# The last sequence in half sequences from dt_proj on, a place of its own for its result, and the bias as a two-row float32r product

## The chip, the cores and the metric

The kernel runs on the 8 cores of one Trainium2 chip. Each core has five engines that run their own instruction lists and meet through semaphores: TensorE (PE; its weight loads are shown as PEld), VectorE (DVE), ScalarE (ACT), GpSimd (POOL) and SyncE (SP, which here issues DMAs). An engine works through its list in the order in which it is written, and an instruction whose wait isn't fulfilled holds all behind it. The metric is the time on the device, in microseconds, of the slowest core.

## The reference, cut to what matters

32 sequences of 512 token ids; every core gets 4 of them, and there is no traffic between cores. Per sequence (T = 512 tokens, 256 features, 512 inner channels):

```python
h = weight[x] * keep_mask[x]                                # gather
n = layernorm(h)
u, res = split(n @ in_proj_w.T, [512, 256])                 # u: 512 channels, res: 256
u = causal_conv4(u) + conv_b                                # depthwise, 4 taps
gated = u * sigmoid(softplus(u @ dt_proj_w.T + dt_proj_b))
ys = scan(state * 0.9 + gated * 0.1)                        # along the tokens
h2 = h + ys @ out_proj_w.T + res
xq, xs = mx_quantize(layernorm(h2))                         # blocks of 32, fp6 grid
out = h2 + (xq * xs) @ wd.T + bias                          # wd: the same quantiser on the weight
```

## The kernel before, in words

**Tiling.** A sequence is 4 chunks of 128 tokens (C = 4), 4 tiles of 128 inner channels (M = 4) and 2 tiles of 128 features (KD = 2). Most products run as three float32r products: an operand a is split into a_hi (ScalarE's copy to float32r) and a_lo (a minus a_hi, by GpSimd or VectorE), and hi*hi, lo*hi and hi*lo are summed in one PSUM bank. A few products are plain float32: the last merge, the linear layer of sequences 2 and 3, and the bias rows.

**Steps of a sequence s.** TensorE: in_proj (u, into PSUM), then dt_proj (z: per channel tile m and contraction tile k, lines 1148, 1149 and 1154), out_proj (lines 1182, 1183, 1186; it stands ahead of the scan, since both are linear), merge (turns the scanned result back to tokens by the identity and adds the residual rows of in_proj, lines 1202 to 1204), a transposition of the quantised xd, and linear. ScalarE: the first tap of the convolution, u_hi, tanh on z in PSUM (sigmoid of softplus is written with a tanh, and the gate is (tanh + 3) * u), g_hi, normalise2 (n2), and copies of the transposed xd. VectorE: the other taps, the gate, the scan along the tokens (line 822), add_h (h2 = h + PSUM, line 831), the statistics, block_max, block_scale, inverse_scale, round_to_grid and dequantise (lines 859 to 886), and add_linear (line 899). GpSimd: gathers, u_lo, g_lo (line 352), the inverse root of the variance (lines 362 and 370), and some additions. SP loads weights and stores results.

**Order.** All lists are written out by hand, so that the sequences overlap: while TensorE is in dt_proj of sequence 3, VectorE, ScalarE and GpSimd quantise sequence 2. Behind dt_proj of sequence 3 TensorE has, in this order: linear(1); out_proj(3), which accumulates both feature tiles in psT; last_residual (24 float32r products of 256 columns); last_merge (8 float32 products); the transpositions of sequence 2's xd; its bias rows; its linear product; then the bias rows, transpositions and linear products of sequence 3, one chunk of 128 tokens at a time. The quantiser of sequence 3 runs in three parts (LAST_PARTS: chunks 0 and 1, chunk 2, chunk 3).

**The bias.** For sequences 0 and 1 GpSimd adds the bias to h2. For 2 and 3 TensorE puts it into the bank of the linear product: ones[1, 128] times bias[0:1, 256] in float32, once a chunk (line 1275).

**h2.** There are two places for h2, of sequences 0 and 2 and of sequences 1 and 3. So add_h of sequence 3 waits until sequence 1 is stored (`stored[1]`). Sequence 2's linear result is copied out of PSUM by ScalarE (copy_linear, line 581), and GpSimd adds it to h2 (add_copy, line 386); SP stores it half by half, ahead of the parts of sequence 3 on its queue.

Of the kernel before, what the change touches and what calls it, by code (L numbers as in the profile page):

```python
# [25 lines left out]
F32R = mybir.dt.float32r  # L26
# [6 lines left out]
P = 128  # L33
# [19 lines left out]
def lm_tower_kernel(nc, x, table, in_wT, small, dt_wT, out_wT, ffn_w, ffn_b, out):  # L53
# [14 lines left out]
    with ExitStack() as ctx:  # L68
# [22 lines left out]
        ones = sb("ones", [1, P])  # L91
# [35 lines left out]
        ow_stage = sb("ow_stage", [P, M, D])  # L127

# [44 lines left out]

        y_psum, scan_ready, merged, h2_ready = (
# [32 lines left out]

        def nth(s, part=None):

            return s + 1 + (part or 0)  # L210
# [8 lines left out]
        def linear_result(s, part=None):  # L219
# [3 lines left out]
            bank = (psO_tiles[:, 0], psO_tiles[:, 1], psZ[:, 0])[part].rearrange("p (c d) -> p c d", d=D)  # L223
# [7 lines left out]

        def turned_chunks(s, turn):
            return slice(turn, turn + 1) if s == LAST else half_span(turn)
# [7 lines left out]
        def xd_psum(s, turn):  # L241
            return psU if nth_turn(s, turn) % 2 else psT

        def part_of(s, turn):

            return [part for part, chunks in enumerate(LAST_PARTS) for _ in range(*chunks)][turn] if s == LAST else None
# [4 lines left out]
        def _(sp):  # L251
# [13 lines left out]
            def store(s, chunks=slice(0, C)):  # L265
                sp.dma_start(out_rows[s][:, chunks], h2[:, s % 2, chunks]).then_inc(stored[s % 2], 16)
# [18 lines left out]
        def _(pool):  # L285
# [8 lines left out]
            pool.memset(ones[:], 1.0).then_inc(const_ready, 1)  # L294
# [58 lines left out]


# [99 lines left out]
            split_g(3, 0)  # L454
            split_g(3, 1)
            split_g(3, 2)

            split_g(3, 3)
# [7 lines left out]
        def _(act):  # L466
# [88 lines left out]

            def normalise2(s, part=None):
# [3 lines left out]
                for c in range(C)[span(part)]:  # L560
                    ins = act.activation(n2[:, c, :], h2[:, s % 2, c, :], ACT.Identity, bias=nmr2[:, c:c + 1],
# [7 lines left out]
            def copy_xT(s, turn):  # L569
                t = slice(turned_chunks(s, turn).start * P, turned_chunks(s, turn).stop * P)  # L570
                act.wait_ge(xd_turned, turned_before(s, turn) + 1)
                act.activation(last_xT(s)[:, :, t], xd_psum(s, turn)[:, :, t], ACT.Copy).then_inc(xT_copied, 1)
# [102 lines left out]
            tanh(3, 0)  # L675
            tanh(3, 1)
            split_g(3, 0)
            tanh(3, 2)
            split_g(3, 1)
            normalise2(2)  # L680
            split_g(3, 2)
            tanh(3, 3)

            split_g(3, 3)
# [12 lines left out]

        @block.vector
        def _(dve):
# [118 lines left out]
            def scan(s, d):  # L818
                dve.wait_ge(y_psum[d], s + 1)
                if s > 0:  # L820
                    dve.wait_ge(merged[1], s)
# [599 lines left out]
```

## Time and profile before

| | us |
|---|---|
| median of 3 runs (lowest, highest) | 157.93 (157.61, 159.16) |
| the profiled execution | 157.74 |
| its span on the slowest core (core 4) | 155.9 |
| spans of the eight cores | 151.3 to 155.9 |
| busy on core 4: PE, PEld, DVE, ACT, POOL | 142.6, 118.4, 117.7, 82.5, 90.8 |

Times in the rows are microseconds from the start of the core's span unless marked ns. A line L1148 is line 1148 of the kernel. Matmuls overlap, and the end of each is modelled: a timeline shows a product longer than the distance to the next, and the chain shows the distances. "clock" is the TensorE clock that was granted, as a share of 2.4 GHz. A bracket at the end of a row is the idle time ahead of the instruction and what ended it.

### The profile page before, as it was taken

To read this page: it belongs to the slowest core of one execution; us is meant where nothing else is said; L and a number is where in the kernel's file an instruction comes from. 1 tells how busy PE (TensorE), PEld (TensorE's weight loads), DVE (VectorE), ACT (ScalarE), POOL (GpSimd) and SP (SyncE) were. 2 spreads that over 40 slices of the span, in tenths; PEclk is the share of its full clock that TensorE was granted. 3 is DMA by queue.
4 is the path that set the end of the run, shared out by engine and by line. 5 is a ranking of instruction groups with operands and counts; after the bars stand their busy time and mean duration, and the time that the engine had idled before them with its cause. 6 is when DMAs were issued, how large, how long until landed. Compare 5 with 4: busy or idle time off the path is not lost.

```text
span 155.9 us, 2033 instructions; the slowest of 8 cores (151.3 to 155.9 us)
## 1 busy us (share of the span) xinstructions
PE 142.6 (91%) x708; PEld 118.4 (76%) x708; DVE 117.7 (75%) x200; ACT 82.5 (53%) x157; POOL 90.8 (58%) x102
## 2 busy tenths in 40 slices
PE   0086999999999999999999899999999999999992
PEld 0093977887888898888898789877988888977581
DVE  0068599999899989999999456999991399589312
ACT  3254757588997665599814476534233940054210
POOL 6769949987998816579936236295261660030600
PEclk9999569999999999999999999999999999999659
DMA  3988921003100020000000000003000003000033
GB/s 64 232 196 230 237 55 34 2 0 99 40 4 0 6 65 0 0 0 0 0 4 0 0 0 0 0 4 135 0 0 0 0 6 135 0 0 2 19 122 128
DMA packets 5018, 7.10 MB, mean 46 GB/s; under 512 B 784, under 2 KB 3728, under 8 KB 5008
## 3 DMA queue, kind: packets, MB, share of 16 engines
q1 hardware_dynamic: 4240, 4.87, 10.3%
q0 software_dynamic: 768, 2.11, 6.9%
q8 instruction: 5, 0.08, 0.2%
q14 instruction: 5, 0.04, 0.1%
HBM read 4.88 MB, written 2.10 MB: 45 GB/s over the span
## 4 chain that ended last, share of the span: by engine, by line
PE 74%; DVE 14%; issue 7%; ACT 2%; POOL 1%; DVEq 0%; POOLq 0%
PE psT L1154 4%; PE psZ L1148 4%; PE psZ L1149 4%; PE psT L1148 4%; PE psT L1149 4%; PE psZ L1154 4%; DVE u L806 4%; PE psT L1182 4%; PE psT L1186 4%; PE psT L1183 4%; PE psO L1287 3%; PE psZ L1287 3%; PE psU L1126 3%; PE psU L1133 3%; PE psU L1127 3%
## 5 line engine op out<-in xcount | busy, mean ns | idle before, releaser
L352 POOL TENSOR_TENSOR g_lo<-g,g_hi 128x512 fp32r<-128x512 f32 x16 | 21.0, 1322 | 18.0 <-ACT g_hi L553 17.8
L806 DVE SCALAR_TENSOR_TENSOR u<-psU,smalls,u 128x511 f32<-128x511 f32 (+2 forms) x36 | 25.9, 744 | 3.1 <-ACT u L535 2.5
L346 POOL TENSOR_TENSOR u_lo<-u,u_hi 128x512 fp32r<-128x512 f32 x16 | 21.7, 1367 | 9.4 <-ACT u_hi L542 9.0
L303 POOL DMA_INDIRECT rows<-table,ids x16 | 17.6, 1100 | 4.5 <-issue 3.7
L542 ACT ACTIVATE u_hi<-u 128x512 fp32r<-128x512 f32 x16 | 10.0, 631 | 12.8 <-DVE u L806 12.6
L535 ACT ACTIVATE u<-psU,smalls 128x512 f32<-128x512 f32 x12 | 9.2, 779 | 9.1 <-PE psU L1133 7.7
L1148 PE MATMUL psT<-u_hi,dt_hi 128*128 128x512 f32 x32 | 12.9, 404 | 0.0
L1148 PE MATMUL psZ<-u_hi,dt_hi 128*128 128x512 f32 x32 | 12.8, 402 | 0.0
L1182 PE MATMUL psT<-g_hi,ow_hi 128*128 128x512 f32 x32 | 12.8, 399 | 0.0
L1149 PE MATMUL psZ<-u_hi,dt_lo 128*128 128x512 f32 x32 | 12.7, 396 | 0.0
L1186 PE MATMUL psT<-g_lo,ow_hi 128*128 128x512 f32 x32 | 12.7, 396 | 0.0
L1183 PE MATMUL psT<-g_hi,ow_lo 128*128 128x512 f32 x32 | 12.7, 396 | 0.0
L1149 PE MATMUL psT<-u_hi,dt_lo 128*128 128x512 f32 x32 | 12.7, 396 | 0.0
L1298 PE MATMUL psZ<-ident 128*128 128x128 f32 x18 | 4.1, 424 | 8.2 <-DMA rows<-table,ids 8.2
L1154 PE MATMUL psT<-u_lo,dt_hi 128*128 128x512 f32 x32 | 11.4, 396 | 0.0
L1154 PE MATMUL psZ<-u_lo,dt_hi 128*128 128x512 f32 x32 | 10.7, 396 | 0.0
L553 ACT ACTIVATE g_hi<-g 128x512 fp32r<-128x512 f32 x16 | 9.7, 626 | 1.0 <-DVE g L815 1.0
L1298 PEld LDWEIGHTS psZ<-ident 128*128 128x128 f32 x18 | 3.9, 330 | 8.2 <-issue 8.2
L768 DVE BATCH_NORM_STATS2 stats<-rows 128x6 f32<-128x256 f32 x8 | 3.1, 416 | 9.2 <-issue 9.2
L1202 PE MATMUL psO<-in_hi,nT_hi 128*128 128x256 f32 x32 | 9.5, 297 | 0.0
L1126 PE MATMUL psU<-nT_hi,in_hi 128*128 128x512 f32 x22 | 9.4, 426 | 0.0
L822 DVE TENSOR_TENSOR_SCAN scanned<-decay,psT 128x512 f32<-128x512 f32 x8 | 9.3, 1202 | 0.0
(163 smaller groups left out, 396.1 us busy)
## 6 DMA issues: line engine op xcount, KB each, us to landing
dt_stage<-dt_wT SPq DMA_DIRECT2D x4, 256.0 KB
out<-h SPq DMA_DIRECT2D x2, 512.0 KB, 3.5
g<-in_wT SPq DMA_DIRECT2D x1, 768.0 KB, 5.5
out<-h SPq DMA_DIRECT2D x3, 256.0 KB, 2.3
ow_stage<-out_wT SPq DMA_DIRECT2D x1, 512.0 KB
rows<-table,ids POOLq DMA_INDIRECT x16, 3.6
h<-ffn_w SPq DMA_DIRECT2D x1, 256.0 KB
out<-h SPq DMA_DIRECT2D x2, 128.0 KB, 1.8
```

Of the source, the lines that this page charges most:

```text
L303: pool.indirect_dma_start(out=rows[:, s, c, :], out_offset=None, in_=table, in_offset=at).then_inc(done, 16)
L346: pool.tensor_tensor(u_lo[:, m, :], u[:, m, :], f32(u_hi[:, m, :]), ALU.subtract).then_inc(u_lo_ready[m], 1)
L352: pool.tensor_tensor(g_lo[:, m, :], g[:, m, :], f32(g_hi[:, m, :]), ALU.subtract).then_inc(g_lo_ready[m], 1)
L542: act.activation(u_hi[:, m, :], u[:, m, :], ACT.Copy).then_inc(u_hi_ready[m], 1)
L806: dve.scalar_tensor_tensor(u[:, m, back:T], u_psum_tile(s, m)[:, 0:T - back], conv_w[:, m, TAPS - 1 - back:TAPS - back], u[:, m, back:T], ...
L1126: pe.matmul(u_psum_tile(s, m), in_hi[:, k, o], nT_hi[:, s % 2, k, :], start=(k == 0), stop=False)
L1148: pe.matmul(z_psum_tile(m), dt_hi[:, k, o], u_hi[:, k, :], start=(k == 0), stop=False)
L1149: pe.matmul(z_psum_tile(m), dt_lo[:, k, o], u_hi[:, k, :], start=False, stop=False)
L1154: ins = pe.matmul(z_psum_tile(m), dt_hi[:, k, m * P:(m + 1) * P], u_lo[:, k, :], start=False, stop=(k == M - 1))
L1182: pe.matmul(psT[:, d, :], ow_hi[:, k, o], g_hi[:, k, :], start=(k == 0), stop=False)
L1183: pe.matmul(psT[:, d, :], ow_lo[:, k, o], g_hi[:, k, :], start=False, stop=False)
L1186: ins = pe.matmul(psT[:, d, :], ow_hi[:, k, o], g_lo[:, k, :], start=False, stop=(k == M - 1))
```

## The change

From dt_proj on the last sequence is worked in two halves of 256 tokens. Two channel tiles of one half share a PSUM bank (last_z), so one tanh semaphore, one gate, one g_hi and one g_lo serve a pair of channel tiles; a tanh instruction still has one tile, as its bias is one per channel. Out_proj of a half has both feature tiles in one bank of psU. The scan of the second half starts from the last column of the first. TensorE's order behind dt_proj becomes: out_proj, residual of half 0; linear(1); merge of half 0; out_proj, residual of half 1; the bias rows of sequence 2; its first transposition; the merge of half 1; its second transposition; its linear products; and then sequence 3 by parts of 2, 1 and 1 chunks, with the bias rows between. The lists of the other engines are rearranged to suit. h2 of the last sequence gets a place of its own, in the memory in which the dt_proj weights were loaded. The bias is split into a float32r part and the rest, as two rows; a product with two rows of minus ones replaces the float32 product with one row.

```diff
-        ones = sb("ones", [1, P])
+        minus_ones, bias_split, bias_hi = sb("minus_ones", [2, P], F32R), sb("bias_split", [2, D], F32R), sb("bias_hi", [2, D], F32R)
+        last_h2 = dt_stage[:].rearrange("p m o -> p (m o)")[:, 0:C * D].rearrange("p (c d) -> p c d", d=D)
+        def h2_of(s):
+            return last_h2 if s == LAST else h2[:, s % 2]
+        def half_tokens(half):
+            return slice(0, T) if half is None else slice(half * T // 2, (half + 1) * T // 2)
+        def last_z(half, pair):
+            return (psT if pair else psZ)[:, half, :].rearrange("p (m t) -> p m t", m=2)
...
@@ gpsimd
+            def last_split_g(half, pair):
+                ms, t = pair_of(pair), half_tokens(half)
+                pool.wait_ge(g_hi_ready[2 * pair + 1], nth(LAST, half))
+                pool.tensor_tensor(g_lo[:, ms, t], g[:, ms, t], f32(g_hi[:, ms, t]),
+                                   ALU.subtract).then_inc(g_lo_ready[2 * pair + 1], 1)
...
@@ scalar
+            def last_tanh(half, pair):
+                act.wait_ge(z_psum[2 * pair + 1], nth(LAST, half))
+                for m in range(2):
+                    z = last_z(half, pair)[:, m, :]
+                    ins = act.activation(z, z, ACT.Tanh, bias=gate_b[:, 2 * pair + m:2 * pair + m + 1], scale=0.5)
+                ins.then_inc(tanh_ready[2 * pair + 1], 1)
+            def last_split_g(half, pair):
+                ms, t = pair_of(pair), half_tokens(half)
+                act.wait_ge(gated[2 * pair + 1], nth(LAST, half))
+                act.activation(g_hi[:, ms, t], g[:, ms, t], ACT.Copy).then_inc(g_hi_ready[2 * pair + 1], 1)
...
+            last_tanh(0, 0)
+            last_tanh(0, 1)
+            last_split_g(0, 0)
+            last_tanh(1, 0)
+            last_split_g(0, 1)
+            last_tanh(1, 1)
+            last_split_g(1, 0)
+            last_split_g(1, 1)
             normalise2(2)
+            normalise2(LAST, 0)
             copy_xT(2, 0)
             copy_xT(2, 1)
-            normalise2(LAST, 0)
-            copy_linear(0)
             normalise2(LAST, 1)
             normalise2(LAST, 2)
             copy_xT(LAST, 0)
+            copy_linear(0)
+            copy_linear(1)
             copy_xT(LAST, 1)
-            copy_linear(1)
             copy_xT(LAST, 2)
-            copy_xT(LAST, 3)
...
@@ vector
+            def scan(s, d, half=None):
+                t = half_tokens(half)
+                dve.wait_ge(y_psum[d if half is None else 1], nth(s, half))
...
+                carry = 0.0
+                if half:
+                    dve.wait_ge(scan_ready[d], nth(s, half - 1))
+                    carry = scanned[:, d, t.start - 1:t.start]
+                dve.tensor_tensor_scan(scanned[:, d, t], decay[:, t], y_psum_tile(s, d, half), carry, ALU.mult,
                                        ALU.add).then_inc(scan_ready[d], 1)
+            def split_bias():
+                dve.wait_ge(bias_loaded, 16)
+                dve.wait_ge(ident_ready, 1)
+                dve.tensor_copy(bias_hi[:], bias[0:2, :]).then_inc(bias_hi_ready, 1)
+                dve.wait_ge(bias_hi_ready, 1)
+                dve.scalar_tensor_tensor(bias_split[:], f32(bias_hi[:]), ident[0:2, 1:2], bias[0:2, :], ALU.mult,
+                                         ALU.subtract).then_inc(bias_split_ready, 1)
...
             split_xT(1)
+            split_bias()
+            for half in range(2):
+                last_gate(half, 0)
+                last_gate(half, 1)
+            scan(LAST, 0, 0)
+            scan(LAST, 1, 0)
             block_max(2)
-            gate(3, 3)
-            add_linear(1)
             block_scale(2)
             inverse_scale(2)
             round_to_grid(2)
+            add_linear(1)
+            add_h(LAST, 0)
+            statistics2(LAST, 0)
+            last_variance2(0)
             dequantise(2)
+            scan(LAST, 0, 1)
+            scan(LAST, 1, 1)
+            block_max(LAST, 0)
+            add_h(LAST, 1)
+            statistics2(LAST, 1)
             last_variance2(1)
-            block_max(3, 0)
             block_scale(3, 0)
...
@@ tensor
+            def last_out_proj(half):
+                t = half_tokens(half)
+                if half == 0:
+                    pe.wait_ge(xT_lo_ready, 2)
+                for d in range(KD):
+                    o = slice(d * P, (d + 1) * P)
+                    for k in range(M):
+                        if d == 0 and k % 2 == 0:
+                            pe.wait_ge(g_hi_ready[k + 1], nth(LAST, half))
+                        to = y_psum_tile(LAST, d, half)
+                        pe.matmul(to, ow_hi[:, k, o], g_hi[:, k, t], start=(d == 0 and k == 0), stop=False)
+                        pe.matmul(to, ow_lo[:, k, o], g_hi[:, k, t], start=False, stop=False)
+                        if d == 0 and k % 2 == 0:
+                            pe.wait_ge(g_lo_ready[k + 1], nth(LAST, half))
+                        ins = pe.matmul(to, ow_hi[:, k, o], g_lo[:, k, t], start=False,
+                                        stop=(d == KD - 1 and k == M - 1))
+                ins.then_inc(y_psum[1], 1)
...
-                    pe.matmul(to, ones[:], bias[0:1, :], start=(c == first), stop=False)
+                    pe.matmul(to, minus_ones[:], bias_split[:], start=(c == first), stop=False)
...
-            dt_proj(3, (0, 1), (0, 1))
+            last_dt_proj(0, 0, (0, 1))
+            last_dt_proj(1, 0, (0, 1))
             merge(2, 0)
             merge(2, 1)
             transpose_all_xd(1)
-            dt_proj(3, (2, 3), (0, 1))
-            for m in range(M):
-                dt_proj(3, (m,), (2, 3))
+            last_dt_proj(0, 1, (0, 1))
+            last_dt_proj(1, 1, (0, 1))
+            for half in range(2):
+                last_dt_proj(half, 0, (2, 3))
+                last_dt_proj(half, 1, (2, 3))
+            last_out_proj(0)
+            last_residual(0)
             linear(1)
-            out_proj(3)
-            last_residual()
-            last_merge()
-            transpose_xd(2, 0)
-            transpose_xd(2, 1)
-            pe.wait_ge(bias_loaded, 16)
+            last_merge(0)
+            last_out_proj(1)
+            last_residual(1)
+            pe.wait_ge(bias_split_ready, 1)
             bias_rows(2, 0)
             bias_rows(2, 1)
+            transpose_xd(2, 0)
+            last_merge(1)
+            transpose_xd(2, 1)
             last_linear(2, 0)
             last_linear(2, 1)
             bias_rows(LAST, 0)
+            transpose_xd(LAST, 0)
+            last_linear(LAST, 0)
             bias_rows(LAST, 1)
-            transpose_xd(LAST, 0)
             transpose_xd(LAST, 1)
-            last_linear(LAST, 0)
             bias_rows(LAST, 2)
             transpose_xd(LAST, 2)
             last_linear(LAST, 1)
-            transpose_xd(LAST, 3)
             last_linear(LAST, 2)
-            last_linear(LAST, 3)
```

last_dt_proj runs, for one half, one pair of channel tiles and two contraction tiles, the three float32r products of each, 256 columns wide; last_gate is the gate of a pair; both are written as the functions shown. The linear result of the last chunk goes to psU instead of psZ, and the transposed xd of both sequences to the two banks of psT in turn.

## Rows read from the trace of the kernel before

**Rows 1.** Cores: span and mean granted clock of the whole execution.
```profile
core 3: 155.1 us, clock 0.978
core 4: 155.9 us, clock 0.955
```

**Rows 2.** Chain of core 4, 104 us on: start us, us, engine tile line xcount.
```profile
125.91 0.24 PE psT L1182
...
131.53 0.12 PE psO L1202
...
134.40 1.78 PE psO L1238 x16
136.19 0.44 PE psU L1082 x4
...
137.06 1.92 PE psZ L1275 x8
...
142.63 1.49 PE psO L1275 x6
...
144.52 0.39 ACT xT L572
...
153.20 0.42 DVE h L899
```

**Rows 3.** Stages of core 4: engines' busy us, then clock, DMA share, GB/s.
```profile
85.00:88.00 3.00, 2.56 (x17) 1.93 (x16) 1.24 (x3) 0.52 (x1) 1.55 (x4) 1.00 0.00 0
136.00:139.00 3.00, 3.00 (x19) 2.31 (x17) 2.86 (x10) 1.19 (x3) 0.89 (x2) 1.00 0.00 0
145.00:145.50 0.50, 0.50 (x2) 0.45 (x3) 0.40 (x2) 0.50 (x2) 0.00 (x0) 0.74 0.00 0
146.00:148.00 2.00, 2.00 (x5) 0.70 (x5) 0.00 (x0) 0.00 (x0) 2.00 (x2) 0.50 0.04 16
152.00:152.50 0.50, 0.50 (x3) 0.44 (x3) 0.16 (x1) 0.00 (x0) 0.00 (x0) 0.93 0.98 348
```

**Rows 4.** Timeline of TensorE on core 3, tail: start us, us of all.
```profile
145.08 1.56 PE L1275 MATMUL psO<-bias,ones 1*128 1x256 f32 x6
...
151.39 1.03 PE L1287 MATMUL psZ<-ffn_T,xT 128*128 128x256 f32 x4
```

**Rows 5.** Timeline of ScalarE on core 4.
```profile
118.85 0.67 ACT L547 ACTIVATE psZ<-psZ,gate_b 128x512 f32<-128x512 f32 x1 [3.19 <-PE psZ L1154]
...
122.77 2.08 ACT L561 ACTIVATE n<-h,nmr,rstd 128x256 f32<-128x256 f32 x4
...
136.66 0.60 ACT L572 ACTIVATE xT<-psU 128x512 f32<-128x512 f32 x1 [9.29 <-PE psU L1082]
```

**Rows 6.** Timeline of GpSimd on core 4.
```profile
125.45 1.30 POOL L352 TENSOR_TENSOR g_lo<-g,g_hi 128x512 fp32r<-128x512 f32 x1 [1.21 <-ACT g_hi L553]
```

**Rows 7.** Timeline of VectorE on core 4.
```profile
103.33 1.78 DVE L886 SCALAR_TENSOR_TENSOR xd<-q,bscale 128x1024 f32<-128x1024 fp8e4 x1
...
124.88 1.22 DVE L859 TENSOR_REDUCE amax<-n 128x32 f32<-128x1024 f32 x1 [1.83 <-ACT n L561]
...
131.66 2.33 DVE L822 TENSOR_TENSOR_SCAN scanned<-decay,psT 128x512 f32<-128x512 f32 x2
135.78 0.69 DVE L831 TENSOR_TENSOR h<-rows,psO 128x512 f32<-128x512 f32 x1 [1.79 <-PE psO L1238]
...
137.65 0.17 DVE L854 TENSOR_SCALAR ve<-mv 128x2 f32<-128x2 f32 x1
...
140.74 0.17 DVE L865 TENSOR_SCALAR bscale<-amax 128x16 f32<-128x16 f32 x1
...
142.04 0.69 DVE L886 SCALAR_TENSOR_TENSOR xd<-q,bscale 128x512 f32<-128x512 fp8e4 x1
```

**Rows 8.** Chain of core 4, sequence 0's quantiser.
```profile
72.02 0.47 DVE bscale L865
```

**Rows 9.** Timeline of TensorE on core 4, with the wait ahead of it.
```profile
86.38 1.06 PE L1071 MATMUL psU<-ident,xd 128*128 128x128 f32 x8 [0.44 <-DVE nT_lo L795]
```

More of the change, by code:

```diff
@@ L241, in xd_psum @@
         def xd_psum(s, turn):
-            return psU if nth_turn(s, turn) % 2 else psT
+            chunks = turned_chunks(s, turn)
+            tokens = (chunks.stop - chunks.start) * P
+            return psT[:, (nth_turn(s, turn) - 1) % 2, 0:KD * tokens].rearrange("p (k t) -> p k t", k=KD)
         def part_of(s, turn):
-            return [part for part, chunks in enumerate(LAST_PARTS) for _ in range(*chunks)][turn] if s == LAST else None
+            return turn if s == LAST else None
         block = ctx.enter_context(nc.Block())
@@ L894, in add_linear @@
             def add_linear(s, part=None):
[L895 removed]
+                h2_part = h2_of(s)[:, span(part)]
                 if s < 2:
@@ L1078, in transpose_xd @@
                     pe.wait_ge(xT_copied, nth_turn(s, turn) - 2)
-                to = xd_psum(s, turn)
-                for c in range(C)[turned_chunks(s, turn)]:
+                elif turn == 0:
+                    pe.wait_ge(gated[3], nth(LAST, 1))
+                to, chunks = xd_psum(s, turn), range(C)[turned_chunks(s, turn)]
+                for c in chunks:
                     for k in range(KD):
-                        ins = pe.transpose(to[:, k, c * P:(c + 1) * P], xd[:, c, k * P:(k + 1) * P], ident[:])
+                        ins = pe.transpose(to[:, k, (c - chunks[0]) * P:(c - chunks[0] + 1) * P], xd[:, c, k * P:(k + 1) * P], ident[:])
                 ins.then_inc(xd_turned, 1)
@@ L1170, in dt_proj, with last_dt_proj @@
                         dt_lo_product(s, m, k)
+            def last_dt_proj(half, pair, ks):
+                t = half_tokens(half)
+                if ks[0] == 0:
+                    if pair == 0:
+                        pe.wait_ge(gated[half], LAST)
+                    else:
+                        pe.wait_ge(scan_ready[half], LAST)
+                for k in ks:
+                    pe.wait_ge(u_hi_ready[k], NSEQ)
+                    pe.wait_ge(u_lo_ready[k], NSEQ)
+                    for m in range(2):
+                        to, o = last_z(half, pair)[:, m, :], slice((2 * pair + m) * P, (2 * pair + m + 1) * P)
+                        pe.matmul(to, dt_hi[:, k, o], u_hi[:, k, t], start=(k == 0 and m == 0), stop=False)
+                        pe.matmul(to, dt_lo[:, k, o], u_hi[:, k, t], start=False, stop=False)
+                        ins = pe.matmul(to, dt_hi[:, k, o], u_lo[:, k, t], start=False, stop=(k == M - 1 and m == 1))
+                if ks[-1] == M - 1:
+                    ins.then_inc(z_psum[2 * pair + 1], 1)
+            def last_out_proj(half):
+                t = half_tokens(half)
+                if half == 0:
+                    pe.wait_ge(xT_lo_ready, 2)
[12 more added lines that the diff above has]
+                ins.then_inc(y_psum[1], 1)
             def out_proj_k(s, d, k):
@@ L1250, in linear @@
                 else:
-                    for m in range(2):
-                        pe.wait_ge(gated[m], NSEQ)
+                    pe.wait_ge(gated[1], nth(LAST, 1))
                 to = linear_result(s)
```

82 lines of the change are left out of this document (35 added, 47 removed).

## Prediction

> **What bounds the kernel now.** I read the cores first [rows 1]: the slowest, core 4, spans 155.9 us, and the profiled execution took 157.74, so 1.84 us lie around the span; that execution stands 0.19 below the median of the runs shown (157.93). Then the chain of core 4 [rows 2]. From 104 us to 142.63 almost every piece of it is a TensorE product, one behind the other with no wait, so there the order and price of products are the time, and another engine costs only where it is late. Behind 142.63 the chain alternates: bias products, a transposition, a copy by ScalarE, a linear product. Then the clock [rows 3]: core 4 has it at 1.00 (2.4 GHz) in 136 to 139 and at 0.50 (1.2 GHz) in 146 to 148. Last a core whose clock held in the tail: core 3 goes from the start of the bias products (145.08) to the end of its last linear product (151.39 + 1.03 = 152.42) in 7.34 us [rows 4], where core 4 needs 142.63 to 153.20, 10.6 us [rows 2]. Core 3 spans 155.1 all the same, because it is late: it comes to those bias products 2.5 us behind core 4. So two things set the maximum over eight cores: cores that are late, and cores that lose about 3 us to the half clock.
>
> **Unit prices, from core 4** [rows 2]. Out_proj's 24 products of 512 columns take 125.91 to 131.53: 0.234 each. The residual's 24 of 256 columns take 131.53 to 134.40: 0.120. Sequence 2's 4 bias products, 256 columns in float32 (two records each), take 1.92: 0.48. Its 8 linear products take from 138.98 (137.06 + 1.92) to 142.63, 3.65: 0.456. The last merge's 8 take 1.78: 0.222. Four transpositions take 0.44: 0.11.
>
> **Halves.** Linear of sequence 1 has 24 products of 256 columns, 2.88, so dt_proj ends at 125.91 - 2.88 = 123.03. 48 products of dt_proj (24 ahead of the merge of sequence 2 or just behind it, 24 after) become 96 of half the width, out_proj's 24 become 48. A half costs 0.120 against 0.117: plus 0.25 for dt_proj (it ends at 123.28) and plus 0.12 for out_proj.
>
> **The bias product.** A float32r product with two rows to contract isn't in the trace. Its ends are 0.120 (the residual's float32r product of the same 256 columns) and 0.48 (the bias product as it is). I take 0.120, the only float32r row of this width. All 8 then take 0.96 instead of 3.84, minus 2.9: half of it ahead of sequence 2's linear, half in the tail. The two VectorE instructions that split the bias have no row; ends 0.17 (the smallest instruction, at 137.65) and 0.69 (512 columns, at 135.78) [rows 7]. They stand ahead of the first gate, where VectorE waits for a tanh that starts at 118.85 [rows 5]: nothing; without that cover at most 1.4.
>
> **The gate in pairs, and one stall.** The last four groups of 12 half products (1.44 each) end at 118.96, 120.4, 121.84 and 123.28. A tanh of 512 columns costs 0.67, a copy of 512 0.60 [rows 5], a copy of 256 0.39 [rows 2], so a tanh of 256 about 0.46 and two in a row 0.8. A gate is a 512-column VectorE instruction, 0.69 as add_h's [rows 7]. For the second pair of half 0: tanh 120.4 to 121.25, gate to 121.95; ScalarE first does the tanh of half 1's first pair, which is queued ahead (121.9 to 122.7), then g_hi (0.6) to 123.3; GpSimd's g_lo takes 1.30 [rows 6], to 124.6. TensorE starts out_proj of half 0 at 123.28, wants that g_lo 8 products later, at 124.24, and waits 0.4. It ends at 126.55. Half 1's g_lo is all there by 127.4, long before it is wanted: no second stall.
>
> **What fills the scans' wait.** Behind out_proj of half 0 TensorE has residual (1.44), linear of sequence 1 (2.88) and the half merge (0.89): 131.76. Then out_proj of half 1 (2.88) to 134.64, residual to 136.08, bias rows (0.48) to 136.56, transposition to 137.00, half merge to 137.89, transposition to 138.33, linear (3.65) to 141.98. Before: 142.63. Minus 0.65, that is 1.44 less for bias, 0.37 more for halves, 0.4 for the stall.
>
> **Is VectorE late for that?** It has one long queue from 126.55 [rows 7, 8]: two half scans (2.33 for two whole ones; ends half and whole; I take half, since tanh and copies shrink nearly so), block_max 1.22, scale 0.47 and the reciprocal no more, rounding and add_linear 1.2 each (1024 columns, as block_max), add_h to variance 2.04 (135.78 to 137.82), dequantise 1.2, two half scans: 136.8. TensorE wants the last of them at 137.00: cover 0.2. Sequence 2's normalise (2.08 [rows 5]) moves behind the half splits, to 125.4 to 127.5; block_max, behind the scans, wants it at 127.7. Add_linear wants linear at 130.9, as rounding ends. GpSimd's root for half 0 falls beside dequantise. The trace has one dequantise of 1.78 [rows 7], so two engines may hinder each other; I let the last block_max come 1 us later for it, which ends 0.3 behind the merge. The Trainium skill, page "SBUF — State Buffer", section "Who interferes with whom", says that a VectorE instruction with two SBUF inputs and a GpSimd instruction that reads SBUF hold each other off; by it the root starts when dequantise has ended, which is the same 0.3, and without it that would be nothing.
>
> From the merge at 137.89 VectorE needs these 0.3, 2.04 to the variance and 1.99 from scale to dequantise (140.74 to 142.73): xd of the first two chunks stands at 142.2. TensorE, with 0.24 of bias rows behind 141.98, comes at 142.22. The two run level: a faster TensorE would gain nothing more here.
>
> **The tail.** From 142.25: four transpositions 0.44; ScalarE's copy of 512 columns 0.60, TensorE idle; linear of two chunks 1.83 (to 145.2); bias 0.12, transposition 0.22, copy 0.39 (the other bias row and transposition beside it); two linear products twice, 0.91 each: 147.8. From 141.98 that is 5.83 against 7.27 (core 3's 7.34 less 0.07, by which its first record begins early). Minus 1.44. On SP's queue the second store of sequence 2 stands ahead of the last sequence's; GpSimd's two adds for it, each taken at g_lo's 1.30, run from 144.8 to 147.4, ahead of the last VectorE add at 148.2. The last sequence's own h2 takes the wait for sequence 1's store off add_h. Before, add_h came long after that store; now it stands right behind the add_linear that releases the store and would have waited. So the new home costs nothing and gains nothing against before.
>
> **Sum at full clock**: minus 0.65 and minus 1.44, 2.1 us. Core 3 goes from 155.1 to 153.0. Core 4 without a fall comes to 150.8 (last product at 147.8, and 2.7 behind it, from 153.20 to 155.9, plus waits). The late core sets the time: 153.0 + 1.84 = 154.8. With no core that late it is 152.6.
>
> **Does the clock fall?** On core 4 it fell at 145.2 (0.74 in 145 to 145.5 [rows 3]), behind bias products, transposition and the wait for ScalarE's copy, 142.63 to 144.9. The changed tail has 0.24 + 0.44 + 0.65 = 1.3 us of that kind instead of 2.3. At 86 a wait of 0.44 with eight transpositions behind it makes 1.3 us too [rows 9], and the clock stayed at 1.00 in 85 to 88 [rows 3]. So I forecast no fall. The Trainium skill, page "TensorE: Matmul & The Clock Gate", section "Part 4: PE-mode transpose", says that a transpose doesn't count as busy for the clock as a product does. By it the changed tail could still lose its clock, which is rival 1; the stretch at 86 speaks against it.
>
> **Rivals.**
> 1. The half clock stays in the tail. From 143.3 some 4.0 us of TensorE's work take twice as long: core 4 at 154.8, time 156.6; 154.8 with a fall halfway. For it: core 4 now; against it: the shorter stretch. 0.18.
> 2. VectorE's queue is late: a half scan costs as much as a whole one, for its start-up and carry. Two pairs then end 2.3 later in all, at 139.1, and the half merge 2.1 after 137.0: 156.9, or 155.7 if it costs three quarters. 0.09.
> 3. The bias product is no cheaper: 2.9 come back but for what lies beside ScalarE's copy, 157.0 to 157.7. 0.06.
> 4. Slower: the clock falls already around 137, where bias rows, transpositions and half merge follow each other for 2.25 us, and stays low as on core 4, 145.2 to 152.1, 6.8 us [rows 3]. That costs 3.4: core 3 at 156.4, time 158.2; a fall that lasts to the last product costs 5 or more, 159.9. It decides once a late core runs over 5.8 us at half clock (twice the 2.9 between 153.0 and 155.9). Against it: transpositions and bias stood there for 2.79 us before (136.19 to 138.98), with the clock at 1.00 [rows 2, 3]. 0.12.
>
> **How the numbers follow.** The forecast, 154.8, has 0.55; its own range is 152.6 to 156.0. The range 152.8 to 157.4 holds that with rivals 1 and 2 and some of 3, and leaves out rival 4. One per cent, 1.6 us, is about what a measurement of this kernel can tell. Faster by over 1% (below 156.35): 0.55, two thirds of rival 1 (0.12), most of rival 2 (0.07), and 0.02: 0.76. Slower by over 1% (above 159.5): half of rival 4, 0.06. Within: 0.18.
>
> **What would show it.** Bias products 0.12 apart; one gap of about 0.4 in out_proj of half 0, released by g_lo; half scans of 0.6; no TensorE wait ahead of the second half merge; sequence 2's linear ending 0.65 earlier, counted from in_proj's end; one wait of 0.65 for ScalarE's copy; 5.8 us from there to the last product; clock 1.00 in the tail of most cores. I am wrong if the second half merge waits over 1 us for scans, if half-width products cost more than 0.125, or if the clock falls on a late core.

## The result, and the profile after

The changed kernel takes 156.3 us (median of 11 runs, 154.28 to 157.16), the kernel before 157.87 on the same chip (11 runs, 157.28 to 159.16): a ratio of 0.987, with a 95% interval of 0.983 to 0.991. This ratio and those below compare the fast executions alone (8 of these 11, without 156.60 to 157.16); the medians of all differ by 1.0%. The forecast was 154.8, 2.0% less than before; measured is 1.0 to 1.3% less.

The profiled execution took 156.21, and these are the cores (span, mean granted clock):

```profile
core: us from the first to the last instruction, mean granted TensorE clock
...
core 3: 151.4 us, clock 0.996
core 4: 154.4 us, clock 0.978
```

Core 4, the slowest, isn't slow in the part that was changed: it comes to it late. To see that, cut each core's time behind in_proj of the last sequence at three records of TensorE's timeline: the first product of its dt_proj, the first of sequence 2's linear, and the end of the last linear product. On core 4 of the changed kernel they stand at 109.53, 141.05 and 151.52. On core 3 of before they were 109.52, 141.43 and 152.42 (the last from [rows 4]), so these two cores are late by the same amount and can be compared piece by piece:

| | dt_proj to linear(2) | linear(2) to last product | last product to end of span | together |
|---|---|---|---|---|
| before, five cores | 31.9 | 10.99 | 2.65 to 2.97 | 45.5 to 45.8 |
| before, cores 0, 4, 5 (clock falls) | 31.9 | 14.26 | 2.63 to 2.73 | 48.8 to 48.9 |
| after, all eight cores | 31.5 to 31.6 | 10.47 | 2.76 to 3.05 | 44.8 to 45.0 |

So two things happened. At full clock TensorE saves 0.9 us (0.36 + 0.52), where 2.1 was forecast. And the fall of the clock, which cost three cores 3.27 us, is gone on all eight. The start of that dt_proj ranges over the cores from 105.8 to 109.5 before and from 106.3 to 109.5 after; the profiled executions of the variants lie in 105.6 to 110.3. This lateness is not the change's, and the core that is late now sets the time alone. Its cause stays open. Core 4's clock did fall early (0.66 from 15 to 20 us, 0.77 from 30 to 35, 1.00 from 40 on), but core 5 has 0.53 from 15 to 20 and 0.79 from 20 to 25 and starts that dt_proj at 106.91.

The chain of waits of core 4, the answer to [rows 2] (start, duration, what):

```profile
138.63 0.66 PE psZ L1369 x4
139.30 0.59 PE psT L1140 x4
139.88 0.89 PE psO L1333 x8
140.78 0.44 PE psT L1140 x4
141.21 3.46 PE psZ L1381 x16
144.67 0.43 PE psO L1369 x2
145.10 0.60 PE psT L1140 x4
...
145.72 0.61 ACT xT L607
...
146.37 1.99 PE psO L1381 x8
148.37 0.31 PE psO L1369
148.67 0.37 PE psT L1140 x2
149.04 0.31 PE psU L1369
149.36 0.37 PE psT L1140 x2
149.72 0.93 PE psO L1381 x4
150.65 0.88 PE psU L1381 x4
...
151.55 0.42 DVE dt_stage L953
```

L1369 is the bias product, L1140 the transposition, L1333 the merge, L1381 linear. The shape is the forecast one: bias, transposition, half merge, transposition, linear, then one wait for ScalarE (0.61), with no wait ahead of the merge. The prices are not: four bias products take 0.66, two take 0.43, one takes 0.31, and the transpositions that follow take 0.59 and 0.60 where four of them cost 0.44 two lines further down, and 0.37 for two.

What the prediction said of the other engines stands in the timeline of core 4 (start, busy, instruction; in brackets the idle time ahead of it and what ended it):

```profile
127.02 0.39 PE L1264 MATMUL psU<-g_lo,ow_hi 128*128 128x256 f32 x1 [0.42 <-POOL g_lo L377]
...
129.21 1.26 DVE L867 TENSOR_TENSOR_SCAN scanned<-decay,psU 128x256 f32<-128x256 f32 x2 [2.03 <-PE psU L1264]
...
136.67 1.22 DVE L940 SCALAR_TENSOR_TENSOR xd<-q,bscale 128x1024 f32<-128x1024 fp8e4 x1
136.84 1.60 POOL L395 TENSOR_TENSOR rstd<-ve,neg_half 128x2 f32<-128x2 f32 x1 [7.22 <-DVE ve L908]
137.80 1.38 DVE L867 TENSOR_TENSOR_SCAN scanned<-decay,scanned,psU 128x256 f32<-128x256 f32 x2
139.88 0.69 DVE L913 TENSOR_REDUCE amax<-n 128x16 f32<-128x512 f32 x1 [0.69 <-ACT n L596]
...
144.60 0.29 PEld L1369 LDWEIGHTS psO<-bias_split,minus_ones 2*128 2x128 f32 x2 [0.33 <-issue]
```

The stall of out_proj is 0.42 and comes from g_lo; two half scans take 1.26 and 1.38 instead of 2.33 [rows 7]; block_max of half 0 waits 0.69 for normalise2. The last line is the one to remember: ahead of the weight load of the bias rows (PEld) 0.33 us stand idle, for no wait that the profile shows. The trace of before (core 4) has such idle time ahead of the loads of its one-row float32 products, and ahead of the loads that follow them:

```profile
138.91 3.32 PEld L1287 LDWEIGHTS psZ<-ffn_T,xT 128*128 128x128 f32 x16 [0.33 <-issue]
142.56 1.16 PEld L1275 LDWEIGHTS psO<-bias,ones 1*128 1x128 f32 x6 [0.33 <-issue]
144.05 0.20 PEld L1082 LDWEIGHTS psU<-ident,xd 128*128 128x128 f32 x2 [0.33 <-issue]
```

Last the clock of core 4 in the tail (stretch, its length, busy time of PE, PEld, DVE, ACT, POOL, granted clock, DMA), the answer to [rows 3]: it keeps 1.00 (2.4 GHz) through the wait for ScalarE's copy.

```profile
145.00:146.00 1.00, 0.68 (x5) 0.42 (x4) 0.97 (x6) 0.40 (x2) 0.00 (x0) 1.00 0.02 8
146.00:149.00 3.00, 2.63 (x12) 1.85 (x12) 2.06 (x6) 1.30 (x3) 1.29 (x2) 1.00 0.00 0
```

### The profile page after: what moved, and what is told of

It reads as the page before. It is cut to its first block, busy times and chain, and to the rows that moved or that the text cites. A ratio compares the mean times of both kernels' runs of the same rounds, so it can differ in the third digit from the quotient of the medians.

```text
span 154.4 us, 2180 instructions; the slowest of 8 cores (151.3 to 154.4 us)
## 1 busy us (share of the span) xinstructions
PE 137.3 (89%) x772; PEld 118.3 (77%) x772; DVE 119.2 (77%) x204; ACT 83.1 (54%) x160; POOL 92.0 (60%) x102
## 4 chain that ended last, share of the span: by engine, by line
PE 65%; DVE 20%; ACT 5%; DMA 4%; issue 2%; POOL 2%; SPq 0%; DVEq 0%; ACTq 0%; POOLq 0%
DVE u L838 8%; DMA g<-in_wT 4%; PE psZ L1212 3%; PE psT L1212 3%; PE psZ L1206 3%; PE psT L1207 3%; PE psT L1206 3%; PE psT L1278 2%; PE psT L1277 2%; PE psT L1281 2%; PE psZ L1207 2%; PE psZ L1381 2%; PE psU L1191 2%; PE psU L1184 2%; PE psU L1185 2%
## 5 line engine op out<-in xcount | busy, mean ns | idle before, releaser
L371 POOL TENSOR_TENSOR g_lo<-g,g_hi 128x512 fp32r<-128x512 f32 x12 | 16.7, 1403 | 13.5 <-ACT g_hi L576 13.5
L1206 PE MATMUL psZ<-u_hi,dt_hi 128*128 128x512 f32 x24 | 9.8, 407 | 2.2 <-ACT u_hi L565 2.2
L1206 PE MATMUL psT<-u_hi,dt_hi 128*128 128x512 f32 x24 | 9.9, 412 | 0.0
L1207 PE MATMUL psT<-u_hi,dt_lo 128*128 128x512 f32 x24 | 9.8, 407 | 0.0
L1277 PE MATMUL psT<-g_hi,ow_hi 128*128 128x512 f32 x24 | 9.6, 400 | 0.0
L1278 PE MATMUL psT<-g_hi,ow_lo 128*128 128x512 f32 x24 | 9.5, 396 | 0.0
L1281 PE MATMUL psT<-g_lo,ow_hi 128*128 128x512 f32 x24 | 9.5, 396 | 0.0
L1207 PE MATMUL psZ<-u_hi,dt_lo 128*128 128x512 f32 x24 | 9.5, 396 | 0.0
L1299 PE MATMUL psO<-in_hi,nT_lo 128*128 128x256 f32 x32 | 9.0, 281 | 0.0
L1298 PE MATMUL psO<-in_lo,nT_hi 128*128 128x256 f32 x32 | 9.0, 281 | 0.0
```

The source lines that it names most:

```text
L371: pool.tensor_tensor(g_lo[:, m, :], g[:, m, :], f32(g_hi[:, m, :]), ALU.subtract).then_inc(g_lo_ready[m], 1)
L1206: pe.matmul(z_psum_tile(m), dt_hi[:, k, o], u_hi[:, k, :], start=(k == 0), stop=False)
L1207: pe.matmul(z_psum_tile(m), dt_lo[:, k, o], u_hi[:, k, :], start=False, stop=False)
L1277: pe.matmul(psT[:, d, :], ow_hi[:, k, o], g_hi[:, k, :], start=(k == 0), stop=False)
L1278: pe.matmul(psT[:, d, :], ow_lo[:, k, o], g_hi[:, k, :], start=False, stop=False)
L1281: ins = pe.matmul(psT[:, d, :], ow_hi[:, k, o], g_lo[:, k, :], start=False, stop=(k == M - 1))
```

## Experiments

Three reasons were weighed for the 1.2 us that are missing at full clock: that a group of products with few rows has a price of its own, to go in and to come out; that the halves cost more than they were put at; that TensorE pays when float32 and float32r products follow each other. A fourth question was what keeps the clock up. Each variant is measured by its time and by the cuts of the table above, which repeat to within 0.2 us over the cores of one execution wherever the clock holds.

**The bias alone.** The kernel before with the split bias and the two-row product, and no halves.

```diff
-            ones = sb("ones", [1, P])
+            minus_ones, bias_split, bias_hi = sb("minus_ones", [2, P], F32R), sb("bias_split", [2, D], F32R), sb("bias_hi", [2, D], F32R)
...
-                    pe.matmul(to, ones[:], bias[0:1, :], start=(c == first), stop=False)
+                    pe.matmul(to, minus_ones[:], bias_split[:], start=(c == first), stop=False)
```

> The kernel before with the two-row float32r bias product alone; no halves, h2 where it was. Theory A (a weight load with few rows isn't taken ahead beside full-height products, so every group of bias products pays a fixed 0.2 to 0.35 us on top of 0.12 a product): groups of 4, 3 and 1 take about 0.66, 0.55 and 0.31, and the first transposition of the last sequence then waits for VectorE's xd instead of for bias products; at full clock the tail gains about 1.5 us, ratio to before 0.990. Theory B (halves make the gain): ratio 1.00. If the clock still falls in the tail on some cores, the ratio is nearer to 0.995.

Measured: 155.92 us (6 runs), ratio 0.986 (0.981 to 0.991). From dt_proj to the last product 41.29 at full clock, 1.6 less than before (the forecast took 2.9 for the bias), and 0.7 less than the whole change. The clock fell on four of eight cores (1, 2, 5, 7), where the tail takes 12.24 instead of 10.65. On the cores where it held, 4.06 to 4.21 us lie behind the last product instead of 2.65 to 2.97; the reason is seen below. So the bias alone gives the whole gain in time that the change shows, by another way: on top of it the halves cost 0.7 us at full clock, and what they add is that the clock holds on all eight cores.

**The halves alone.** The changed kernel with the old bias product.

```diff
-                    pe.matmul(to, minus_ones[:], bias_split[:], start=(c == first), stop=False)
+                    pe.matmul(to, ones[:], bias[0:1, :], start=(c == first), stop=False)
```

> The changed kernel with the float32 one-row bias product back. If the bias product carries the gain, the order in halves costs time by itself: sequence 2's linear ends 1.3 us later than in the changed kernel, and the three later groups add about 0.3 to 0.55 each; slower than the changed kernel by 2 us or more, ratio to before 1.00 to 1.01, more where the longer stretch of bias products lets the clock fall again. If halves carry it, ratio 0.99.

Measured: 161.31 us, ratio 1.013 (1.007 to 1.020): slower than before. At full clock 32.85 + 11.67 = 44.5, that is 1.6 more than before's 42.89; and the clock fell on two cores (0 and 3), which need 15.9 in the tail. On core 3 it had fallen once before, among the one-row bias products, transpositions and half merge, so that linear(2) starts 34.48 behind dt_proj:

```profile
138.00:141.00 3.00, 3.00 (x15) 3.00 (x15) 0.33 (x1) 0.60 (x1) 0.00 (x0) 0.50 0.00 0
```

The 0.95 ahead of linear(2) are the halves. That the tail is 0.68 longer is argued, not shown: in the order of before TensorE's bias products stand where it would otherwise wait for VectorE's xd (the bias alone shortened that tail by only 0.34), and in the order by halves nothing of that wait is left to hide them.

**The same product with 128 rows.** The changed kernel with minus_ones and bias_split widened to 128 rows, 126 of them zeros: the same sums and the same float32r type, and no bias product with few rows is left.

```diff
-        minus_ones, bias_split, bias_hi = sb("minus_ones", [2, P], F32R), sb("bias_split", [2, D], F32R), sb("bias_hi", [2, D], F32R)
+        minus_ones, bias_split, bias_hi = sb("minus_ones", [P, P], F32R), sb("bias_split", [P, D], F32R), sb("bias_hi", [2, D], F32R)
...
+            dve.memset(f32(bias_split[:]), 0.0).then_inc(bias_zeroed, 1)
```

> The changed kernel with the same product over 128 rows, of which 126 hold zeros. Theory A: a bias product costs 0.12 wherever it stands, the gap ahead of its weight load and of the next is gone, and the tail from the first bias product of the last sequence to the last linear product falls from 6.9 to about 6.0 us; ratio to the changed kernel 0.994. Theory C (the fixed cost comes from changing between float32r and float32): groups stay at 0.31 to 0.43 and the time at that of the changed kernel.

Measured: 156.22 us, ratio 0.984 (0.977 to 0.991). The chain of its slowest core (core 7):

```profile
138.45 0.47 PE psZ L1371 x4
138.93 0.44 PE psT L1142 x4
139.36 0.89 PE psO L1335 x8
140.25 0.44 PE psT L1142 x4
140.69 3.46 PE psZ L1383 x16
144.15 0.23 PE psO L1371 x2
144.38 0.55 PE psT L1142 x4
...
145.61 1.99 PE psO L1383 x8
147.60 0.12 PE psO L1371
147.72 0.23 PE psT L1142 x2
...
147.97 0.39 ACT xT L607
...
148.41 1.13 PE psO L1383 x4
```

Four bias products now take 0.47, two 0.23, one 0.12, and the transpositions behind them 0.44 and 0.23: the price that was forecast, from more rows to load and the same columns. From dt_proj to the last product it is 41.1, minus 0.9 against the changed kernel, although TensorE now waits for a second copy of ScalarE's (0.39). It still has float32 products of linear next to float32r bias products, so the third reason falls.

The time didn't follow, and the engines behind the last product show why (POOL and SP's queue of the same core):

```profile
147.19 2.50 POOL L411 TENSOR_TENSOR h<-h,linear_copy 128x512 f32<-128x512 f32 x2 [3.73 <-DVE xd L941]
148.49 1.60 SPq L285 DMA_DIRECT2D out<-h  x2
150.13 1.51 SPq L285 DMA_DIRECT2D out<-dt_stage  x3
```

GpSimd's add_copy begins with the last xd, whatever TensorE saves, and needs 2.50 for two halves; SP's second store of sequence 2 waits for it and the stores of the last sequence queue behind that. 3.5 to 4.5 us lie behind the last product instead of 2.8 to 3.05. That is the same loss as on the full-clock cores of the first experiment.

**No bias at all.** The changed kernel without split_bias and without its products, so that the outputs of sequences 2 and 3 lack the bias.

```diff
-                    pe.matmul(to, minus_ones[:], bias_split[:], start=(c == first), stop=False)
...
-                                        start=False, stop=(c == bank_chunks[-1] and k == KD - 1))
+                                        start=(c == bank_chunks[0] and k == 0),
+                                        stop=(c == bank_chunks[-1] and k == KD - 1))
```

> The changed kernel without its bias products: the output of sequences 2 and 3 lacks the bias. It bounds what any cheaper bias product can give. By theory A some 1.0 us less than the changed kernel, ratio to it 0.993, with the first transposition of the last sequence then waiting for VectorE's xd; if bias products lie beside other work it is no faster.

Measured: 155.86 us, ratio 0.980 (0.975 to 0.986); 40.95 to the last product and 3.4 to 3.8 behind it. Without any bias product TensorE is at best 0.2 faster than with the 128-row ones: nothing more is to be had there, and the rest is again lost behind the last product.

**128 rows, and the adds moved.** The third experiment, with sequence 2's linear result added on VectorE straight from PSUM, behind its last dequantise, and copy_linear and add_copy gone.

```diff
-            copy_linear(0)
-            copy_linear(1)
...
-            add_copy(0)
-            add_copy(1)
...
+            def add_half_linear(half):
+                cs = half_span(half)
+                dve.wait_ge(half_linear_psum if half == 0 else linear_psum, 1 if half == 0 else 3)
+                dve.tensor_tensor(h2[:, 0, cs], h2[:, 0, cs], linear_result(2)[:, cs], ALU.add).then_inc(copy_added, 1)
```

> The changed kernel with the bias product over 128 rows, and sequence 2's linear result added by VectorE out of PSUM, behind its last dequantise, instead of copied by ScalarE and added by GpSimd. Theory S (in e3 the 0.9 us that TensorE gained were lost behind the last product, because GpSimd's second add releases the second store of sequence 2 late and the last sequence's stores stand behind it on SP's queue): last product to the end of the span falls from 3.4 to 4.5 us back to 2.7 to 3.0, the stretch from dt_proj's start to the last product stays at 41.1, ratio to the changed kernel 0.993. Rival (the stores are bound by what the memory takes): it stays over 3.4 us and the time at that of the changed kernel.

Measured: 155.15 us, ratio 0.984 (0.974 to 0.994). 41.2 to the last product and 2.6 to 3.3 behind it: together 43.8 to 44.5 from dt_proj to the end of the span on every core, against 44.8 to 45.0 of the changed kernel. SP's stores now stand close behind each other (core 1, whose last product ends at 148.60):

```profile
145.85 0.97 SPq L285 DMA_DIRECT2D out<-h  x2
147.05 2.38 SPq L285 DMA_DIRECT2D out<-dt_stage  x3
```

**The adds alone.** The changed kernel with the moved adds, and the two-row product kept; the edit is that of the one before.

> The changed kernel with VectorE's adds alone; bias product with two rows. Theory S: there the stores are hardly late (2.9 us behind the last product on most cores), so 0.1 to 0.2 us, ratio to the changed kernel 0.999. If VectorE's two adds of 0.7 stand in the way of the last sequence's add, slower by up to 0.5 us.

Measured: 155.4 us, ratio 0.988 (0.982 to 0.995). 10.47 in the tail, as in the changed kernel, and 2.6 to 2.9 behind the last product, 0.2 less. So the moved adds are worth little by themselves: they matter once TensorE is faster.

**The kernel before with 128 rows.** The first experiment with 128 rows, and half 1's add of sequence 2 on VectorE.

```diff
-        minus_ones, bias_split, bias_hi = sb("minus_ones", [2, P], F32R), sb("bias_split", [2, D], F32R), sb("bias_hi", [2, D], F32R)
+        minus_ones, bias_split, bias_hi = sb("minus_ones", [P, P], F32R), sb("bias_split", [P, D], F32R), sb("bias_hi", [2, D], F32R)
...
+            sp.wait_ge(half_added, 1)
+            store(2, half_span(1))
...
+            add_half_linear()
```

> The kernel before with the bias product over 128 rows and the second half of sequence 2's add on VectorE, no halves. Full clock: 41.1 us from dt_proj's start to the last product, as the changed kernel with 128 rows, so halves give nothing there. Theory H (the clock falls on a core where about 2.3 us of bias products, transpositions and waits lie between two linear products): the stretch is 2.3 us here, and two to four cores of eight lose 1.5 us or more in the tail; ratio to before 0.985. If the clock has nothing to do with that stretch, it falls on none, as in the changed kernel.

Measured: 156.39 us (12 runs), ratio 0.993 (0.989 to 0.998). At full clock 30.37 + 10.61 = 40.97, 0.15 less than the same bias product with halves (the third experiment); the halves cost 0.9 ahead of linear(2) and give back 0.7 in the tail, where without them TensorE waits for VectorE's xd (1.39 us on core 2). But the clock fell on four cores (2, 3, 5, 6), where the tail takes 12.26.

**The same with work in the gap.** Four float32r products of 512 columns, whose result nobody uses, ahead of the first transposition of the last sequence.

```diff
             bias_rows(LAST, 1)
+            for i in range(4):
+                pe.matmul(psT[:, 0, :], ow_hi[:, i, 0:P], g_hi[:, i, :], start=(i == 0), stop=(i == 3))
```

> The same kernel with four float32r products of 512 columns (0.94 us, results unused) in the wait for VectorE's xd, ahead of the last sequence's first transposition. Theory H: the stretch without products falls to about 1.3 us, no core loses its clock in the tail, the stretch from dt_proj's start to the last product is 41.1 to 41.3 us on all eight cores; ratio to before 0.975 to 0.98. If the wait's filling doesn't matter, two to four cores fall as without it.

Measured: 155.05 us, ratio 0.986 (0.980 to 0.992). The clock held on all eight cores, all of which take 40.97. On core 2 the gap between the end of linear(2) and the first linear product of the last sequence, and the 3 us behind it, without the four products (first fence) and with them (second):

```profile
140.00:142.70 2.70, 1.08 (x8) 0.64 (x6) 2.53 (x8) 1.36 (x4) 0.00 (x0) 1.00 0.01 3
142.70:145.70 3.00, 2.97 (x11) 2.53 (x12) 2.37 (x8) 0.63 (x2) 0.98 (x1) 0.67 0.00 0
```

```profile
141.10:143.80 2.70, 1.99 (x13) 1.23 (x11) 2.53 (x8) 1.36 (x4) 0.00 (x0) 1.00 0.01 3
143.80:146.80 3.00, 3.00 (x16) 2.63 (x17) 2.90 (x8) 0.98 (x3) 1.02 (x1) 1.00 0.00 0
```

The gap is equally long. What differs is what TensorE does in it, 1.08 us of bias rows and transpositions or 1.99 with the four products; behind it the clock is 0.67 in the one and 1.00 in the other. So the products in the gap kept the clock on this execution's eight cores; the mean clocks of the other executions, below, agree. The time is that of the best version with halves (155.15): the halves aren't needed for it.

**Again, side by side, and the price of a group.** The best variant and the changed kernel once more, and a third kernel: the changed one with each of sequence 2's bias products ahead of its own chunk's transpositions. That has the same eight products in seven groups instead of four.

```diff
+                    if with_bias:
+                        pe.wait_ge(result_ready, 2)
+                        pe.matmul(linear_result(s)[:, c], minus_ones[:], bias_split[:], start=(c == chunks[0]), stop=False)
...
-            bias_rows(2, 0)
-            bias_rows(2, 1)
-            transpose_xd(2, 0)
+            transpose_xd(2, 0, with_bias=True)
```

> The kernel of f1 once more, beside the changed kernel on one chip. If the per-core gains hold (0.9 us between dt_proj's start and the last product, 0.1 to 0.2 behind it), the time is 1.0 us below the changed kernel and the ratio to before 0.980 to 0.984.

> The changed kernel itself, for the comparison on the same chip: ratio to before 0.987, no core with a clock fall between the linear products.

> The changed kernel with sequence 2's four bias products not in one group but each ahead of its chunk's two transpositions: three groups more, no product more. Theory A (a fixed price for each group with few rows among full-height work, 0.2 to go in and 0.15 to come out): sequence 2's linear starts 0.9 to 1.1 us later, 32.5 us behind dt_proj's start instead of 31.55. If the price were per product, it would start at the same time.

Measured, medians: 155.13 (12 runs), 156.06 (12) and 156.55 (10), the kernel before 158.52 (29). Their ratios to the kernel before are 0.995, 1.001 and 1.000, with intervals that hold 1, because only its three quickest executions (155.02, 155.97 and 156.32) enter them; so the three are compared with each other. In those three no core's mean clock is below 0.977: where its clock holds, the kernel before comes near the changed one. The best variant is 0.9 below the changed kernel, and by the cuts 44.2 to 44.7 against 44.7 to 45.4 over the cores. The third kernel takes 32.62 from dt_proj to linear(2) instead of 31.56, and exactly the same tail: three more groups, no more products, 1.06 us, so 0.35 a group. TensorE's timeline of its core 0:

```profile
136.51 0.38 PE L1141 MATMUL psZ<-bias_split,minus_ones 2*128 2x256 f32 x1
136.82 0.44 PE L1143 MATMUL psT<-ident,xd 128*128 128x128 f32 x2
137.19 0.38 PE L1141 MATMUL psZ<-bias_split,minus_ones 2*128 2x256 f32 x1
137.51 0.44 PE L1143 MATMUL psT<-ident,xd 128*128 128x128 f32 x2
```

From start to start a bias product takes 0.31 and two transpositions 0.37, 0.68 together, where 128-row ones take 0.12 and 0.23.

## Why the prediction was right and where it missed

**The sum at full clock missed: 2.1 forecast, 0.9 measured.** The step that failed is the bias product: "I take 0.120, the only float32r row of this width." 0.120 is right for a product that stands among its like, and with 128 rows all eight cost it. With two rows each group costs some 0.35 more, split between the products and the transpositions behind them. The changed kernel has four such groups: the three of the tail cost 0.59 (10.47 against 9.88), less than three times 0.35, since with 128 rows TensorE waits for ScalarE's second copy, as it doesn't with two, and the one ahead of linear(2) 0.32 (31.56 against 31.24, means of eight cores). The price could have been read before: the three idle 0.33 on PEld shown above stand at the edges of the one-row groups. The prediction priced a new group by the row of its product and left out the rows at its edges. In the range of the bias product, 0.120 to 0.48, a single one measured 0.31 plus 0.15 on its neighbour: near the dear end.

**The rest of the tail.** The tail was put at 5.83 from linear(2)'s end; it measured 151.53 - 144.67 = 6.86, and 6.27 with 128 rows (150.42 - 144.15). So 0.44 of the miss has another reason, and 0.38 of it is this: a linear group that begins behind a wait for ScalarE takes longer than a steady one, 1.99 for eight products where 1.83 was taken and 1.13 for four where 0.91 was. Ahead of the tail linear(2) was quicker than taken, 3.46 for 3.65.

**Held:** the stall in out_proj (0.4 forecast, 0.42), the half scans (1.2, 1.26), no wait ahead of the half merge, and one wait for ScalarE (0.65 with its edges: 145.72 to 146.37). The end of linear(2) came 0.48 earlier counted from dt_proj's start, where 0.65 was forecast: 0.32 lost to the group's price, some of it won back in linear(2).

That TensorE and VectorE run nearly level behind linear(2) was right, but not that a faster TensorE would gain nothing: the xd of the last sequence's first two chunks ends at 144.73 and TensorE comes for it at 145.10; with 128 rows it comes at 144.38, and the xd has ended at 144.21. GpSimd's root beside dequantise took 1.60, where the next one took 0.70 in the same trace. "SBUF — State Buffer" of the Trainium skill, section "Who interferes with whom", says that two such instructions hold each other off, and the trace agrees with it. Half products cost what was said: the halves add 0.9 ahead of linear(2) with either cheap bias product, against the forecast 0.25 + 0.12 + 0.4.

**The clock, forecast not to fall, held.** The stretch between the linear products went from 2.33 to 1.70 us on all eight cores; 1.3 was forecast, and the bias groups and the transpositions behind them are the difference. Over the profiled executions the clock fell in the tail on 3 of 8 cores before, 4 with the bias alone, 2 with the halves alone and 4 with 128 rows on the kernel before; their stretches there are 2.3 to 2.7 long. It fell on none of the 64 cores of the eight executions whose stretch is 1.46 to 1.71, and on none of the 8 whose stretch of 2.66 holds four products. The mean clocks of all executions agree. On no core of the 23 executions of the changed kernel, nor of the 6 with the four products, is the mean below 0.974; of 57 executions of the kernel before, 44 have a core between 0.954 and 0.968, and so have 4 of 6 with the bias alone and 7 of 12 with 128 rows on the kernel before. Idle time alone doesn't explain a fall: on core 4 of before TensorE is busy for 2.10 of the 2.30 us ahead of the fall, with one-row products and transpositions.

```profile
142.60:144.90 2.30, 2.10 (x11) 1.41 (x10) 2.27 (x10) 0.38 (x2) 0.00 (x0) 1.00 0.00 0
144.90:147.90 3.00, 2.94 (x7) 1.50 (x7) 0.55 (x2) 0.78 (x3) 2.21 (x2) 0.56 0.01 2
```

"TensorE: Matmul & The Clock Gate" of the Trainium skill says in "Part 4: PE-mode transpose" that a transposition doesn't count as busy as a product does. The two rows agree with it, and so do the four products that kept the clock. One-row products aren't needed for a fall, since it came with 128 rows too, there with TensorE idle for most of the gap; which share transpositions, few rows and idle time have, no run tells apart. Rival 1, built on that rule, named a real danger, to which the changed kernel's 1.70 didn't come.

**The other rivals.** Half scans weren't dear (rival 2). Rival 3, a bias product no cheaper, is the nearest to what was seen: it is cheaper, but by 1.6 us in the order of before and by 2.5 in the order by halves (44.5 to 42.0), where 2.9 was taken. Rival 4, a fall already around 137, didn't come in the changed kernel, whose clock is 1.00 there; with the one-row products in the same order it came on one core of eight.

**The time.** 109.53 + 41.99 + 2.88 = 154.4 for the late core, against the forecast 153.0: 1.2 from TensorE and 0.2 behind the last product, which is gone where the adds are moved. The forecast's reading that a late core would set the time was right; that a core came just as late again (109.53 against 109.52) was luck. Between the slowest cores of the two profiled executions (155.9 and 154.4) lie 1.5 us: 0.8 because a core with a fallen clock no longer sets the time, and 0.7 that the late core gained. The median, 156.3, lies in the stated range, but 0.3 above the part of it (152.6 to 156.0) that was kept for the forecast itself. That the new home of h2 costs and gains nothing was not tried by itself.

## What to carry to other kernels

Price an inserted instruction with its edges: a product with one or two rows among 128-row ones cost some 0.35 us more per group here, whatever its number, and padding its rows with zeros to 128 cost nothing here. When the chain is a TensorE list, look for the stretch in which it only transposes and waits, since a fall of the clock there cost 1.6 to 4.2 us here; either shorten it or put products into it. And once the front is faster, look at what the last stores queue behind: here most of the 0.9 us that the padding gave stood behind an addition on GpSimd until that was moved.

## What the runs showed of the hardware that was not expected

A weight load of two rows takes as long as one of 128 (0.18 and 0.19 us); but 0.17 to 0.33 stand idle ahead of it beside 128-row products, and in the trace of before 0.33 ahead of the 128-row load behind a one-row one (two of the rows above). With 128 rows in the bias product no load of the bias rows or of the transpositions behind them shows such a wait. The Trainium skill, "TensorE: Matmul & The Clock Gate", "Step-by-step: what each phase is for", says that a load's time goes by columns and that the number of rows doesn't matter: for the load's own time the trace agrees; the idle time ahead of it comes on top. It is the change from many rows to few and back that costs, not the few rows: inside a group the next products follow at 0.12 (one takes 0.31, two 0.43, four 0.66).

The price of a fall goes with how long the clock then stays at 1.2 GHz: 3.27 us before, where core 4 has 0.50 from 145.5 to 152; 1.6 with the bias alone, where core 2 has it from 146.5 to 149.5; 4.2 with the halves alone, where core 0 has it from 147.5 past the last product at 156.45.
